# Latent attention: context keys and values of the first three tiles made ahead of the loop

### What is the reference?

```python
# first block: causal attention, then 8 experts of which each row uses 2
x = x + tanh(g_xattn[0]) * xattn0(layernorm(x), ctx)
x = x + tanh(g_ffn[0]) * experts(layernorm(x))        # top 2 of 8
# second block: _L1_xattn_ref(ctx, layernorm(x), mask, ...), 16 heads of 64
xn = layernorm(ctx) * ln_x_g + ln_x_b
ln = layernorm(latents) * ln_l_g + ln_l_b
q  = ln @ Wq
kv = concatenate([xn @ Wkv, ln @ Wkv], axis=1)        # context and latents
qn = rmsnorm(q, qn_g) * scale
kn = rmsnorm(k, kn_g)                                 # of each head, over its 64 numbers
attn = softmax(mask(qn @ kn.T))
x = x + tanh(g_xattn[1]) * ((attn @ v) @ Wout + bout)
# then a feed forward with rounded weights and activations (ternary)
```

### What does the change do?

For tiles 0 to 2 (`HOISTED` = 3) the keys and values of the context are made apart from those of the latents. The context rows of these tiles are turned, scaled and split during the experts' steps 14 to 22. There are 6 units of context keys and 6 of values (a unit is a half of the heads of one tile, 512 columns). Units 0 to 3 are made between the experts' last products and the loop, in place of 32 of the 40 unread products; units 4 and 5 are made inside the loop, at its steps 4 and 6, where nothing stood in the new order (keys of latents are made at even groups only). Keys and values of these tiles are kept in `kT_first` and `v_first`, which lie on the experts' weights, so they are written after the experts' last product. For tiles 3 to 7 nothing changes.

```diff
+    LOW_CONTEXT = 20
...
+            if live(k, LOW_CONTEXT, hoisted):
+                low_context(pool, k - LOW_CONTEXT)
...
-    QUERIES_FIRST = (5, 7)
-    FETCH, FIRST_STEPS = 2, 7
+    FETCH = 2
+    HOISTED = 3
+    EARLY_UNITS = 4
+    CONTEXT_UNITS = 2 * HOISTED
+    QUERIES, KEYS, LATENT_KEYS, CONTEXT_KEYS = range(4)
...
+    cT = m.sb("cT", [P, 2, 3, S])
+    c_h, c_l = (m.sb(n, [P, HOISTED, 3, S], BF16) for n in ("c_h", "c_l"))
+    kT_first = w_h[:, 0:W_Q].bitcast(F32).rearrange("p (t c q n) -> p t c q n", t=HOISTED, c=8, q=4)
+    v_first = w_l[:, 0:W_Q].bitcast(F32).rearrange("p (t q n) -> p t q n", t=HOISTED, q=2)
...
+    ps_early_keys, ps_early_values = (banks[6], banks[4], banks[3], banks[6]), (banks[5], banks[0])
+    ps_c = banks[3][:, 2 * P:3 * P]
...
+    def kinds(g):
+
+        if g >= 4 * HOISTED:
+            return [QUERIES, KEYS] if g % 2 == 0 else [KEYS]
+        if g % 2 == 0:
+            return [QUERIES, LATENT_KEYS]
+        return [CONTEXT_KEYS] if early_unit(g) < CONTEXT_UNITS else []
+
+    def early_unit(g):
+
+        return EARLY_UNITS + g // 2
+
+    def slot_of(kind, g):
+        return 0 if kind == QUERIES else 1 + g % 2
+
+
+    UNITS = [(CONTEXT_KEYS, -1 - p) for p in range(EARLY_UNITS)] + [(kind, g) for g in range(G) for kind in kinds(g)]
+    PLACE = [(2, 0, 1, 2)[n] if n < EARLY_UNITS else slot_of(*UNITS[n]) for n in range(len(UNITS))]
+    LAST_THERE = [max((k for k in range(n) if PLACE[k] == PLACE[n]), default=None) for n in range(len(UNITS))]
+    KEY_TURN = {n: k for k, n in enumerate(n for n, (kind, g) in enumerate(UNITS) if kind != QUERIES)}
...
+    def turn_context(pe, t, step):
+
+        pe.wait_ge(context_normed, t + 1)
+        pe.wait_ge(moe.xT_copied, step)
+        pe.transpose(ps_c, ctx_rows[:, t, :], c.ident[:]).then_inc(context_turned, 1)
+
+    def gain_context(act, t, step):
+
+        if t == 0:
+            act.wait_ge(w_in, LOADED)
+        act.wait_ge(context_turned, t + 1)
+        act.wait_ge(moe.x_turned, step + 1)
+        if t >= 2:
+            act.wait_ge(c_l_done, t - 1)
+        act.activation(cT[:, t % 2, 0:2, :].rearrange("p q n -> p (q n)"), ps_c, ACT.Identity, bias=columns[:, 2:3],
+                       scale=columns[:, 0:1]).then_inc(context_gained, 1)
+        act.activation(cT[:, t % 2, 2, :], ps_c[:, 0:S], ACT.Identity, bias=columns[:, 2:3],
+                       scale=columns[:, 0:1]).then_inc(context_gained, 1)
+
+    def high_context(act, t):
+        act.wait_ge(context_gained, 2 * (t + 1))
+        act.copy(c_h[:, t], cT[:, t % 2]).then_inc(c_h_done, 1)
+
+    def low_context(pool, t):
+        pool.wait_ge(c_h_done, t + 1)
+        pool.tensor_tensor(c_l[:, t], cT[:, t % 2], c_h[:, t], ALU.subtract).then_inc(c_l_done, 1)
...
     def gpsimd_start(pool):
         pool.wait_ge(slots_done, 1)
-        pool.wait_ge(experts_out, 16 * NB)
-        for t in range(FETCH):
-            fetch(pool, t)
+        inverse_norm(pool, 0)
+        inverse_norm(pool, 1)
+        pool.wait_ge(moe.y_stored, 16 * NB)
+        fetch(pool, 0)
+        inverse_norm(pool, 2)
+        fetch(pool, 1)
+        inverse_norm(pool, 3)
...
+    def inverse_norm(pool, n):
+        b = PLACE[n]
+        pool.wait_ge(reduced, n + 1)
+        pool.tensor_tensor(rnorm[:, b], square_sums[:, b], c.half_pow[:, 0:8], ALU.pow).then_inc(rnorm_done, 1)
...
+    def place_context_keys(act, p, count):
+        act.wait_ge(k_turned, count)
+        if p == 0:
+            act.wait_ge(moe.down_made, NB)
+        act.copy(kT_first[:, p // 2, 4 * (p % 2):4 * (p % 2) + 4, 1:3, :],
+                 ps_t[:].rearrange("p (c q n) -> p c q n", c=4, q=2)).then_inc(kT_copied, 1)
...
+    def upper_context_values(act, p, src):
+
+        act.wait_ge(v_made, p + 1)
+        act.copy(v_first[0:S, p // 2, 1, HALF * (p % 2):HALF * (p % 2) + HALF], src[0:S, :]).then_inc(v_copied, 1)
+
+    def lower_context_values(eng, p, src, copied):
+
+        eng.wait_ge(v_made, p + 1)
+        cols = slice(HALF * (p % 2), HALF * (p % 2) + HALF)
+        copy = eng.copy if copied is v_copied else eng.tensor_copy
+        copy(v_first[S:P, p // 2, 0, cols], src[S:P, :]).then_inc(copied, 1)
+
+    def scalar_first(act):
+
+        square(act, 0)
+        square(act, 1)
+        act.wait_ge(moe.down_made, NB)
+        upper_context_values(act, 0, ps_early_values[0])
+        square(act, 2)
+        upper_context_values(act, 1, ps_early_values[1])
+        place_context_keys(act, 0, 1)
+        square(act, 3)
+        upper_context_values(act, 2, ps_early_values[0])
+        place_context_keys(act, 1, 2)
+        upper_context_values(act, 3, ps_early_values[1])
+        place_context_keys(act, 2, 3)
+        place_context_keys(act, 3, 4)
 
...
+    def vector_first(dve):
+
+        sum_squares(dve, 0)
+        sum_squares(dve, 1)
+        dve.wait_ge(moe.down_made, NB)
+        lower_context_values(dve, 0, ps_early_values[0], v_lower_copied)
+        normalise(dve, 0)
+        sum_squares(dve, 2)
+        lower_context_values(dve, 1, ps_early_values[1], v_lower_copied)
+        normalise(dve, 1)
+        sum_squares(dve, 3)
+        lower_context_values(dve, 2, ps_early_values[0], v_lower_copied)
+
+    def vector_second(dve):
+        normalise(dve, 2)
+        lower_context_values(dve, 3, ps_early_values[1], v_lower_copied)
+        normalise(dve, 3)
...
+        if s == 0:
+            vector_second(dve)
...
+    def context_keys(pe, p, out):
+        first = W_KV + HALF * (p % 2)
+        three(pe, out[:], context_rows_of(c_h, p, 0), context_rows_of(c_l, p, 0),
+              slice(first, first + HALF)).then_inc(kq_made, 1)
+
+    def context_values(pe, p, out):
+        first = W_KV + INNER + HALF * (p % 2)
+        three(pe, out[:], context_rows_of(c_h, p, 1), context_rows_of(c_l, p, 1),
+              slice(first, first + HALF)).then_inc(v_made, 1)
+
+    def tensor_first(pe):
+
+        pe.wait_ge(moe.hid_done, NB)
+        pe.wait_ge(c_l_done, HOISTED)
+        context_keys(pe, 0, ps_early_keys[0])
+
+    def tensor_second(pe):
+        context_keys(pe, 1, ps_early_keys[1])
+        context_values(pe, 0, ps_early_values[0])
+        context_keys(pe, 2, ps_early_keys[2])
+        pe.wait_ge(moe.y_copied, NB)
+        context_values(pe, 1, ps_early_values[1])
+        turn(pe, 0, k_turned)
+        pe.wait_ge(kq_normed, 1)
+        context_keys(pe, 3, ps_early_keys[3])
+        pe.wait_ge(v_copied, 1)
+        pe.wait_ge(v_lower_copied, 1)
+        context_values(pe, 2, ps_early_values[0])
+        pe.wait_ge(kT_copied, 1)
+        turn(pe, 1, k_turned)
+        pe.wait_ge(v_copied, 2)
+        pe.wait_ge(v_lower_copied, 2)
+        context_values(pe, 3, ps_early_values[1])
+
+    def tensor_third(pe):
+        for n in range(2, EARLY_UNITS):
+            pe.wait_ge(kT_copied, n)
+            turn(pe, n, k_turned)
+
+    def values(pe, s):
+        if late_values(s) is not None:
+            p = late_values(s)
+            pe.wait_ge(v_copied, EARLY_UNITS - 1 if p == EARLY_UNITS else EARLY_UNITS + 2 * (p - EARLY_UNITS))
+            pe.wait_ge(v_lower_copied, EARLY_UNITS - 1)
+            context_values(pe, p, ps_vp)
+        g = s - 7
...
+            for kind, n in products(g):
+                out = ps_kq[PLACE[n]]
+                if LAST_THERE[n] is not None:
+                    pe.wait_ge(kq_normed, LAST_THERE[n] + 1)
+                if kind == QUERIES:
+                    if g == 0:
+                        pe.wait_ge(v_copied, EARLY_UNITS)
+                        pe.wait_ge(v_lower_copied, EARLY_UNITS)
+                    first = W_Q + half * HALF
+                    three(pe, out[:], latents_of(z_h, t), latents_of(z_l, t), slice(first, first + HALF)).then_inc(kq_made, 1)
+                if kind == CONTEXT_KEYS:
+                    context_keys(pe, early_unit(g), out)
+                if kind == LATENT_KEYS:
+                    first = W_KV + half * HALF
+                    three(pe, out[:], latents_of(z_h, t), latents_of(z_l, t), slice(first, first + HALF)).then_inc(kq_made, 1)
...
-        BUSY_FIRST, BUSY = 40, {2: 9}
-        HIGH_AT, LOW_AT, SHARES_AT, WEIGHTS_AT, CONTEXT_AT = 2, 4, 7, 8, 17
+        BUSY_FIRST, BUSY = 8, {2: 9}
+        HIGH_AT, LOW_AT, SHARES_AT, WEIGHTS_AT, CONTEXT_AT = 2, 4, 7, 8, 12
+        TURN_AT, HIGH_CONTEXT_AT, GAINS_AT = 14, 15, 20
...
+                if live(s, TURN_AT, perc.hoisted):
+                    perc.gain_context(act, s - TURN_AT, s)
...
+                if live(s, HIGH_CONTEXT_AT, perc.hoisted):
+                    perc.high_context(act, s - HIGH_CONTEXT_AT)
+            perc.scalar_first(act)
...
-                if s == moe.steps - 1:
-                    perc.prepare(dve)
+                if s == GAINS_AT:
+                    perc.prepare_gain(dve)
+                if s == GAINS_AT + 1:
+                    perc.prepare_mask(dve)
+                if s == GAINS_AT + 2:
+                    perc.prepare_bias(dve)
```

(93 more changed lines are left out.)

223 lines of the change are left out of this document (116 added, 107 removed).

### Where does the old version spend its time?

One profiled execution on the slowest core, in us unless ns is written; L12 is line 12 of the kernel. 1 busy time (PEld: TensorE's weight loads), 2 busy tenths in 40 slices (PEclk: granted clock), 3 DMA queues, 4 the chain that ended last, 5 costly groups with the idle time before them and its releaser, 6 DMA issues. The chain is left out here.

```text
span 370.5 us, 9552 instructions; the slowest of 8 cores (366.0 to 370.5 us)
## 1 busy us (share of the span) xinstructions
PE 304.1 (82%) x3339; PEld 220.6 (60%) x3339; DVE 277.4 (75%) x698; ACT 246.4 (67%) x662; POOL 200.5 (54%) x237
## 2 busy tenths in 40 slices
PE   4869888316999999957889999999999999987652
PEld 1548667203777776424566767787877777765511
DVE  3459884787897777445687878889899998966563
ACT  1478985432756666034789897979989898876242
POOL 4589995325464410367847576776856475612120
PEclk9899997556999999996899999999999999999855
DMA  4803333465122231110000000000000000000000
GB/s 115 247 9 103 106 108 108 141 179 146 42 58 52 50 44 30 30 28 0 17 2 16 3 9 8 2 18 2 16 3 9 3 9 3 9 2 8 3 7 22
DMA packets 12514, 16.35 MB, mean 44 GB/s; under 512 B 1986, under 2 KB 9540, under 8 KB 12468
## 3 DMA queue, kind: packets, MB, share of 16 engines
q1 hardware_dynamic: 10004, 12.66, 11.7%
q0 software_dynamic: 1248, 2.56, 3.9%
q10 hardware_dynamic: 1216, 0.53, 0.6%
HBM read 13.19 MB, written 2.56 MB: 42 GB/s over the span
## 5 line engine op out<-in xcount | busy, mean ns | idle before, releaser
L1172 POOL TENSOR_TENSOR perceiver_rnorm<-perceiver_square_sums,half_pow 128x8 f32<-128x8 f32 x48 | 81.4, 1705 | 18.7 <-DVE perceiver_square_sums L1293 18.4
L1216 ACT ACTIVATE probs<-bank,perceiver_neg_peak 128x128 f32<-128x128 f32 x128 | 45.2, 367 | 4.1 <-DVE perceiver_neg_peak L1256 3.9
L1293 DVE TENSOR_REDUCE perceiver_square_sums<-perceiver_squares 128x8 f32<-128x512 f32 x48 | 31.6, 681 | 16.8 <-ACT perceiver_squares L1183 16.7
L1357 PE MATMUL bank<-w_h,perceiver_z_h 128*128 128x256 bf16 (+1 forms) x144 | 42.0, 292 | 1.6 <-DVE oT L1264 1.3
L919 POOL DMA_INDIRECT experts_rows_blk<-z_out,row_of x23 | 22.9, 995 | 37.3 <-PE bank L949 23.7
L1358 PE MATMUL bank<-w_l,perceiver_z_h 128*128 128x256 bf16 (+1 forms) x144 | 41.8, 290 | 0.0
L1359 PE MATMUL bank<-w_h,perceiver_z_l 128*128 128x256 bf16 (+1 forms) x144 | 41.8, 290 | 0.0
L1285 DVE SCALAR_TENSOR_TENSOR perceiver_qk_n<-perceiver_rnorm,bank 128x512 f32<-128x512 f32 x48 | 32.1, 682 | 5.2 <-POOL perceiver_rnorm L1172 5.2
L1183 ACT ACTIVATE perceiver_squares<-bank 128x512 f32<-128x512 f32 x48 | 27.8, 619 | 3.7 <-PE bank L1359 3.4
L1151 POOL DMA_INDIRECT perceiver_expert_y<-sorted_y,slot x16 | 15.8, 985 | 25.0 <-DMA sorted_y<-experts_rows_blk 21.3
L1216 ACT ACTIVATION_READ_ACCUMULATOR probs<-bank,perceiver_neg_peak 128x1 f32 x128 | 26.3, 206 | 0.0
(11 more groups left out here) (268 smaller groups left out, 897.8 us busy)
## 6 DMA issues: line engine op xcount, KB each, us to landing
attention_raw<-split_w SPq DMA_DIRECT2D x16, 480.0 KB, 3.7
sorted_y<-experts_rows_blk SPq DMA_DIRECT2D x23, 64.0 KB
ternary_raw<-tern_w SPq DMA_DIRECT2D x1, 768.0 KB, 6.1
z_out<-z_rows SPq DMA_DIRECT2D x8, 64.0 KB, 1.9
perceiver_w_out<-perc_out SPq DMA_DIRECT2D x1, 512.0 KB
out<-xres SPq DMA_DIRECT2D x8, 64.0 KB, 1.5
experts_rows_blk<-z_out,row_of POOLq DMA_INDIRECT x23, 3.4
ctx_rows<-ctx ACTq DMA_DIRECT2D x1, 320.0 KB, 8.5
```

Of the source, the lines that this page charges most:

```text
L1172: pool.tensor_tensor(rnorm[:, b], square_sums[:, b], c.half_pow[:, 0:8], ALU.pow).then_inc(rnorm_done, 1)
L1216: act.activation(probs[:, b, u], scores[:, u // 2, u % 2, :], ACT.Exp, bias=neg_peak[:, b, u:u + 1], accum_out=sums[:, b, u:u + 1]).then_i ...
L1293: dve.reduce_sum(square_sums[:, b], squares[:, b].rearrange("p (h d) -> p h d", d=D1), AX.X).then_inc(reduced, 1)
L1357: pe.matmul(out, s_h, w_h[:, cols], start=True, stop=False)
```

### What were the times without the change?

| | |
|---|---|
| time, median of 3 runs (lowest to highest) | 373.96 us (372.45 to 375.05) |
| profiled execution: its time, its span | 372.23 us, 370.5 us |
| spans of the eight cores | 366.0 to 370.5 us |
| TensorE busy, share of the span | 304.1 us (82%) |
| VectorE busy | 277.4 us (75%) |
| ScalarE busy | 246.4 us (67%) |
| GpSimd busy | 200.5 us (54%) |
| TensorE busy from 240 to 260 us (of 20) | 19.32 us, VectorE 18.15, ScalarE 17.43 |
| TensorE busy from 150 to 160 us (of 10) | 8.42 us, of it 40 unread products |
| granted TensorE clock from 160 to 170, from 170 to 180 us | 0.95, 0.54 |
| four transposes that turn a unit of keys, in the loop | 0.66 us from the first's start to the last's end |
| load of ScalarE's exponential table ahead of the loop | 1.28 us, at 146.91 us |

### What did the forecast say?

The prediction took TensorE as the loop's limit and a chain of gathers, norms and turns as the limit ahead of it: 373.96 - 7 + 4 + 0.5 = 371.5 us, with the clock 370.8 us, range 365.5 to 376.5.

### Did it help?

Change in run time: +3.4%.

The changed kernel takes 386.44 us (median of 4 runs, 385.45 to 386.76), the kernel before beside it 373.29 us: ratio 1.0336, 95% interval 1.0295 to 1.0377, so about 13 us slower. The profiled executions took 385.45 us with the change and 372.23 us before; their spans are 383.7 and 370.5 us. Differences between kernels are taken from their ratios to the kernel before beside them, as its own median lay between 373.3 and 374.8 us.

The account below looks back on a forecast made before the run.

Parts of the forecast that it names:

- Less work for TensorE in the loop gives 6.5 to 7.5 us: In the loop, TensorE taken as the limit: four units made ahead save 1.9 us each, counted as 6.5 to 7.5 us.
- ScalarE loses 1.2 us a unit, so it does not take over: In the loop, ScalarE sheds about 1.2 us and VectorE 1.4 us a unit, so neither becomes the limit by itself.
- The start comes 3 to 5 us late: At the loop's start, added powers, normalising, turn, unread products and copy delay the first zT by 3 to 5 us.
- the forecast half microsecond: In the experts, ahead of the loop: turns and copies of the context add about half a microsecond.
- Units 4 and 5 only move within the filling: In the loop's first steps: units 4 and 5 just change place, with no gain or loss counted.
- a shallower dip of the clock gives back a microsecond: Clock, 0.54 from 170 to 180 us before, dips less; may give back about a microsecond, 371.5 to 370.8 us.
- The way to the other side that the prediction named: Ahead of the loop: short work with waits, 1.2 GHz through the filling, start 6 us late, about 377 us; slower-by-over-1% chance 0.16.

### Why was the prediction wrong?

The change was forecast at 370.8 us (365.5 to 376.5) and measured 386.4 us, against 373.3 us before. The main cause has two halves. Making the context's keys and values apart, in units of half the heads of a tile, costs about 10 us, nearly all of it between the first gather and the fifth peak of the scores (a step of the loop has one peak): with these units left out altogether the kernel took 376.8 us. And taking them out of the loop gives no time: even so, with nothing put in their place, the kernel was 0.7% slower than the one before.

- **"Less work for TensorE in the loop gives 6.5 to 7.5 us": this step failed.** TensorE was busy 19.3 of 20 us in the loop, and I took its busy share for the pace. With half of TensorE's products of keys and values left out of the kernel before, in 12 steps of the loop, it took 376.0 us beside 374.8. At the full clock eight steps took 40.3 to 41.1 us in the kernel before, with TensorE busy 37.9 us of them; 39.5 us with half of the products left out (busy 34.3 us), 39.6 us with the change (busy 32.6 us), and 39.6 and 39.7 us with all context units left out (busy 31.9 us). So the work was worth about 1 us in these steps. Where it was taken away the granted clock fell as well: from 180 to 190 us it was 0.66 to 0.83 on all cores but one of the two kernels with work left out, and 1.00 on all cores of the kernel before. From the first peak of the scores to the fifth they took 21.1 us in the median of the cores, the kernel before 19.2, and that is more than the gain.
- What sets the pace instead is, in every second step, a ring: peak, exponentials, two copies of values out of PSUM, turn of the probabilities, scores, peak. It takes 4.75 us with TensorE idle for 1.5 us in it. With one of the two copies left out, that step took 4.30 us at the same clock, and the step without a copy stayed at 4.83. What sets the step without a copy was not tested; in the trace VectorE comes to the peak when its sums of squares are done.
- **"ScalarE loses 1.2 us a unit, so it does not take over": failed in the same place.** It was less busy in the loop (23.6 of 30 us at the full clock, 27.6 before), but the copies of the values of a half were put together in the odd steps, in two pieces of 64 rows at 0.59 us each, and stand in the ring there; before, each step had one copy of 128 rows, at 0.59 us as well. The Trainium skill, "VectorE: DVE Perf Modes", on the TRN2 errata, prices a ScalarE operation from PSUM by its elements along the free axis alone, 172 cycles and one for each element at 1.2 GHz, an estimate of 0.57 us for 512. By that table rows are not in the price; the trace agrees, with 0.58 to 0.59 us for both shapes.
- **"The start comes 3 to 5 us late": the kind of delay was right, the size was off, and one term was missing.** The loop's first product came 7.9 us late. The missing term is the two powers that GpSimd makes ahead of the first gather; only those between and behind the gathers had been counted. The gather came 1.4 us late, about 0.9 us of it by them, and the rest, the forecast half microsecond, by the experts' end. The deviation of tile 0 then came at 162.9 us (forecast 161.7, before 158.9). What was mis-sized stands behind z, the normed rows of tile 0: TensorE had fallen to half its clock while it waited, so the turn of unit 3 took 1.1 instead of 0.7 us and 8 unread products 3.6 instead of the 1.9 us that they took at the full clock, and z's turn stood behind both, at 168.1 instead of 160.1 us. With z made and turned ahead of units 2 and 3 on every engine, all work kept, the kernel took 381.9 us, 5 us less by the ratios. With the nine unread products behind z's turn gone as well it took 379.3 us, 7 us less than the change, and the first product then came as early after the gather as in the kernel before. So about 7 of the 13 us are this order and the unread products in it.
- **"Units 4 and 5 only move within the filling" (the loop's first steps, up to its full run) and "a shallower dip of the clock gives back a microsecond": wrong.** From the first product to the fifth peak 4.2 us more were lost. The dip became longer: 0.67 on average from 160 to 185 us and 0.81 from 185 to 205 us, where it was 0.74 from 160 to 180 us and 1.00 from then on. With 22 more unread products ahead of the loop the clock of the slowest core stayed at 1.00 to 180 us, the first product came 2.4 us earlier after tile 0's deviation, and the kernel was 2.5% slower than before instead of 3.4%. So the low clock ahead of the loop is worth about 3 us of the 13, in part the same microseconds as the order, and is not the main cause. (In the sum this term stood at 0.7 us: 371.5 became 370.8.)
- **The way to the other side that the prediction named** (short pieces of work, low clock through the filling, start 6 us late, 377 us) was what happened at the start, but it was counted with a gain in the loop that isn't there: 377 us and the 7 us of that gain are 384 us. The 377 us themselves are not worked out: the prediction's own terms with a start 6 us late give 373.96 - 7 + 6 + 0.5 = 373.5 us, and for the other 3.5 us it has no term but the clock.

Open: how the last 5.7 us, with the start mended, divide between units 4 and 5 in the first steps, the clock there, VectorE's order of the first units, which the change gave up, and the two powers ahead of the gather. That order is a small part at most: with it given up alone the kernel before took 375.7 us beside 374.8, 0 to 1.6 us by the ratios, though its first steps were longer on every core (15.6 to 15.7 us to the first peak, 14.7 to 15.2 before).

### What carries over to other kernels?

An engine that is 97% busy in a loop need not be all that sets its pace: lay two successive rounds of one instruction side by side and follow the ring between them through all engines. Work taken off an engine is worth what the next longest ring leaves; leave that work out altogether and time the kernel before building a place for it elsewhere. Work that fills a wait belongs behind the chain that ends the wait, on every engine that the chain passes, and unread products count as work where they stand in front of it. What they give back in clock has to be weighed against that: without nine of them the first product here came 2.4 us earlier, and the time fell by 1.8 us.

### What had not been expected of the hardware

TensorE's clock answered to work taken away. In the kernel before the granted clock was 1.00 in every stretch of 10 us from 180 to 250 us, on all eight cores, with TensorE busy 9.2 to 9.8 of 10 us from 190 on on the slowest. With half of its products of keys and values left out in tiles 0 to 2 it was 0.83 from 180 to 190 us on seven of the eight cores, with TensorE busy 7.4 to 7.9 of 10 us, and 0.74 from 200 to 210 us on the eighth; without the context units it was 0.83 from 190 to 210 us on the slowest core, with TensorE busy 7.6 to 8.1 of 10 us. Steps then took 5.3 to 6.5 us instead of 4.5 to 5.2. How long TensorE is busy in a stretch does not tell its clock by itself: with the change it was busy 7.4 and 7.7 of 10 us from 210 to 230 us, at 1.00. The Trainium skill, "TensorE: Matmul & The Clock Gate", says under "What's actually happening" that the gate goes by how busy the array has been recently; the traces agree in that the clock fell where TensorE's work had been taken away; the levels in the rows are 1.2 and 2.4 GHz, mixed within a stretch. So in a loop whose pace is set elsewhere, less work for TensorE can make it slower, by 0.5% and 0.7% in the two runs that left work out.
